# One program per engine across both attention halves and the experts, with the routed sums in PSUM

### What is the reference?

```python
xn = _layernorm(x)
# attention: 16 heads, horizon D = 64, bond width 16
disp, val = xn @ W_disp, xn @ W_val                       # per head
strain = windows(disp, D) - disp                          # (B, head, T, D, 16)
bond = (gelu(strain @ W_strain + rel_pos_emb @ W_pos) @ W_bond)
damage = sigmoid(gelu(strain @ W_dmg + b_dmg) @ W_dmg_out + b_dmg_out)
weights = softmax(where(mask, bond - 10 * damage, -inf))  # over the D positions
attn = einsum(weights, windows(val, D)) @ W_cproj
# experts: 160 of them, 8 per token
probs = sigmoid(xn @ router_w.T + expert_bias)
top_w, top_idx = top_k(probs, 8); top_w = 2.5 * top_w / (sum(top_w) + 1e-9)
routed = sum over the 8 of top_w * (silu(xn @ w_gate[e].T) @ w_down[e].T)
shared = silu(xn @ w_gate_shared.T) @ w_down_shared.T
out = x + attn + routed + shared
```

### Which lines change?

All three parts become functions that return one program per engine, and each engine runs them one after the other in a single block. The experts' buffers are views of the attention's item buffers (`u_dve`, `u_pool`), and their PSUM banks are the attention's. The last steps of the first half no longer finish: their softmax, values and projection are done in the first steps of the second half, behind the experts. The logits of the damage path get one bank instead of two (`ps_d`), so the tanh that reads it comes ahead of the gelu of item 1. The bank that is left (`ps_acc`) holds the routed sums, to which the stored part is added at the end of each pair; the first pair's sums move from item 3 of the next step to item 15 of the same, the second pair's from item 11 to item 7. On GpSimd the spread of the values moves from item 3 to 7, the add into y from item 5 to 12.

The diff, cut to its core and without the changes of indentation:

```diff
-        def attend(c, half):
+        u_dve = sb("u_dve", [P, 3, 8, TC])
+        u_pool = sb("u_pool", [P, 2, 8, TC])
...
+        ps_4 = ctx.enter_context(nc.psum_tensor("ps_4", [P, 4, TC], F32))
+        ps_here = ctx.enter_context(nc.psum_tensor("ps_here", [P, 2, TC], F32))
+        ps_2 = ctx.enter_context(nc.psum_tensor("ps_2", [P, 2, TC], F32))
+        ps_l, ps_d = ps_4[:, 0:2], ps_4[:, 2]
+        ps_acc = ps_4[:, 3].rearrange("p (j c) -> p j c", j=J)
+        ps_u = ps_2[:, 0]
+        ps_o = ps_2[:, 1, 0:J * HH * (HS + 1)].rearrange("p (j h e) -> p j h e", j=J, h=HH)
+        def attention(half):
-            ps_l = c.enter_context(nc.psum_tensor(f"ps_l_{half}", [P, 2, 2, TC], F32))
-            ps_here = c.enter_context(nc.psum_tensor(f"ps_here_{half}", [P, 2, TC], F32))
-            ps_o = c.enter_context(nc.psum_tensor(f"ps_o_{half}", [P, J, HH, HS + 1], F32))
-            ps_u = c.enter_context(nc.psum_tensor(f"ps_u_{half}", [P, TC], F32))
+            ROUND = 2 * TOPK + 1
...
-                for s, st in enumerate(("i", "is", "isa", "isat"), first):
+                for s, st in enumerate((("i", "ies", "iesa", "iesat"), ("isa", "iesaty", "iesat", "iesaty"))[half], first):
                     step(s, s // 2, s % 2, st)
                 with e.Fori(it0 + 2, it0 + NCH // 2 - 1) as it:
                     for par in range(2):
-                        step(it * 2 + par, it, par, ("isat", "isaty")[par])
-                for s, st in enumerate(("isat", "isaty", "sat", "aty", "t", "y"), end - 2):
+                        step(it * 2 + par, it, par, ("iesat", "iesaty")[par])
+                for s, st in enumerate((("iesat", "iesaty", "et"), ("iesat", "iesaty", "esat", "aty", "t", "y"))[half],
+                                       end - 2):
                     step(s, s // 2, s % 2, st)
...
# SyncE, end of the first half
+                if half == 0:
+                    chunk(0, 0, NCH // 2, rest=False)      # windows of the second half's first chunk
+                    for u in range(2):
+                        sp.wait_ge(scattered[u], 16 * NS * (NCH // 2))
+                    return
...
# GpSimd, the gathers
-                                pool.wait_ge(sum_round, NS * (s - first - 1) + 2 * TOPK * (j // 2 + 1))
+                            pool.wait_ge(sum_round, 2 * ROUND * (s - first - 1) + ROUND * (j // 2 + 1))
...
-                            if "a" in st and n == 3 and par == 0:
+                        if "a" in st and n == 7 and par == 0:
                                 spread(it - 1)
-                            if "y" in st and n == 5:
+                        if "y" in st and n == 12:
...
# ScalarE: the tanh, moved from behind the gelu of item n to ahead of it
+                        if n % 4 == 1 and ("i" in st if n > 1 else "e" in st):
+                            k = 4 * s + cgrp - 1
+                            act.wait_ge(item_done, 4 * k + 4)
+                            if some(k - 1):
+                                act.wait_ge(logits_in, k - 1)
+                            act.activation(tanh_sb[:, (cgrp - 1) % 2], ps_d[:], ACT.Tanh,
+                                           bias=hbout[:], scale=0.5).then_inc(tanh_done, 1)
...
# VectorE, the routed sums
+                    before = 2 * ROUND * (t - 1) + ROUND * pair
                         for m in range(2 * TOPK):
                             j = 2 * pair + m % 2
                             i = j * TOPK + m // 2
-                            if m >= 2:
-                                dve.wait_ge(sum_round, NS * (t - 1) + 2 * TOPK * pair + m - 1)
+                        if m < 2:
+                            dve.tensor_scalar(ps_acc[:, j, :], yg[:, i, :], gate_now[:, old, i:i + 1], None,
+                                              ALU.mult).then_inc(sum_round, 1)
+                        else:
+                            dve.wait_ge(sum_round, before + m - 1)
                             dve.scalar_tensor_tensor(
-                                out=acc[:, old, j, :], in0=yg[:, i, :], scalar=gate_now[:, old, i:i + 1],
-                                in1=acc[:, old, j, :], op0=ALU.mult, op1=ALU.add).then_inc(sum_round, 1)
+                                out=ps_acc[:, j, :], in0=yg[:, i, :], scalar=gate_now[:, old, i:i + 1],
+                                in1=ps_acc[:, j, :], op0=ALU.mult, op1=ALU.add).then_inc(sum_round, 1)
+                    if pair == 0:
+                        dve.wait_ge(base_in, 16 * t)
+                    dve.wait_ge(sum_round, before + ROUND - 1)
+                    dve.tensor_tensor(acc[:, old, 2 * pair:2 * pair + 2, :], ps_acc[:, 2 * pair:2 * pair + 2, :],
+                                      acc[:, old, 2 * pair:2 * pair + 2, :], ALU.add).then_inc(sum_round, 1)
...
-                            if half == 1 and "s" in st and n % 8 == 3:
-                                add_routed(s - first, 1 - par, n // 8)
+                        if half == 1 and "s" in st and n == 7 and some(s - first):
+                            add_routed(s - first, 1 - par, 1)
+                        if half == 1 and "i" in st and n == 15:
+                            add_routed(s - first + 1, par, 0)
...
+                if half == 1:
+                    dve.wait_ge(down_done, NBATCH)
+                    for u in range(BUF):
+                        dve.wait_ge(ys_stored[u], 16 * (NBATCH // BUF))
                     steps(dve, step)
...
# TensorE, the items
-                                if n % 4 < 2:
+                            if n % 4 == 0:
                                     if some(4 * s + cgrp - 1):
                                         pe.wait_ge(logits_in, 4 * s + cgrp - 1)
+                            if n % 4 == 1:
+                                if some(4 * s + cgrp):
+                                    pe.wait_ge(tanh_done, 4 * s + cgrp)
                                 pe.wait_ge(gelu_done, NI * s + n + 1)
                                 for d in range(8):
                                     q, g = (d0 + d) % 16 // 4, d % 4
-                                    last = pe.matmul(ps_l[32 * g:32 * g + 32, cgrp % 2, ty, :], wsel[:, ty, q, :],
+                                logit = ps_d if ty else ps_l[:, cgrp % 2]
+                                last = pe.matmul(logit[32 * g:32 * g + 32, :], wsel[:, ty, q, :],
                                                      item_buffer(n)[:, d, :], start=(q == 0), stop=(q == 3))
...
+        def experts():
+            xs, we, ys = (u_dve[:, b].rearrange("p b (i c) -> p b i c", c=C) for b in range(3))
+            xsT, sg, hs = (u_pool[:, 0, 2 * b:2 * b + 2, :] for b in range(3))
+            ps_x, ps_e = ps_here, ps_2
+            ps_z = ps_4[:].rearrange("p (u h) f -> p u h f", u=2)
...
# the experts' TensorE program (SyncE, ScalarE and GpSimd wait for item_done alone)
+                steps_done = NSTEP // 2
+                pe.wait_ge(sub_dve, (NI - NI // 4) * steps_done)
+                pe.wait_ge(logits_in, 4 * steps_done)
+                pe.wait_ge(tanh_done, 4 * steps_done)
+                pe.wait_ge(tokens_in, 4 * (steps_done - 1))
+                pe.wait_ge(band_copied, 8 * (steps_done - 2))
+                pe.wait_ge(o_scaled, steps_done - 2)
                     batches(pe, [(0, turn), (1, up), (2, down)])
...
+        first_half, expert_phase, second_half = attention(0), experts(), attention(1)
+        with nc.Block() as block:
+            @block.sync
+            def _(sp):
+                first_half.sync(sp)
+                expert_phase.sync(sp)
+                second_half.sync(sp)
...
```

More of the change, by code:

```diff
@@ L14 @@
+from collections import namedtuple
 from contextlib import ExitStack
@@ L735, in buffer_free @@
                 return n - 3
[L737 to L769, removed]
-                        sp.sem_inc(held, 1)
-                        if some(16 * u):
-                            sp.wait_ge(band_in, 16 * u)
-                            sp.sem_inc(held, 1)
[L774 to L780, removed]
-                        sp.sem_inc(held, 1)
[L782 to L799, removed]
-                        sp.sem_inc(held, 1)
[L801 to L828, removed]
-                        if some(16 * (t - 1)):
-                            sp.wait_ge(base_in, 16 * (t - 1))
-                            sp.sem_inc(held, 1)
-                        sp.dma_start(acc[:, 1 - par], chunk_rows(part_dram, t - 1)).then_inc(base_in, 16)
-                    def routed(it, par):
-                        if half == 0:
-                            load_rows(it, par)
-                            return
-                        t = 2 * it + par - first
-                        if some(t - 1):
-                            store_routed(t, par)
-                        if some(t):
-                            load_base(t, par)
-                    def chunk(b, tc, it):
-                        full = some(it - it0 - 1)
@@ L858, in chunk @@
```

(85 more changed lines are left out.)

928 lines of the change are left out of this document (476 added, 452 removed).

### Where does the old version spend its time?

One profiled execution on the slowest core, in us unless ns is written; L12 is line 12 of the kernel. 1 busy time (PEld: TensorE's weight loads), 2 busy tenths in 40 slices (PEclk: granted clock), 3 DMA queues, 4 the chain that ended last, 5 costly groups with the idle time before them and its releaser, 6 DMA issues. The chain is left out here.

```text
span 3706.8 us, 64220 instructions
## 1 busy us (share of the span) xinstructions
PE 2501.0 (67%) x21226; PEld 1211.9 (33%) x21226; DVE 2861.7 (77%) x4254; ACT 2500.9 (67%) x1716; POOL 2327.2 (63%) x1604
## 2 busy tenths in 40 slices
PE   4662666776676766767888885566666676667666
PEld 2441112222222222246666661122222222222224
DVE  6888988888888888822433337999999899989981
ACT  1111979988888888843333337878878877778883
POOL 1222888678787878823343437777777777667771
PEclk9886879888888898868999997878778877878885
DMA  6773122222222222226878872222222222222222
GB/s 247 284 277 129 38 78 84 90 88 85 68 86 86 84 97 76 77 89 195 243 243 244 242 241 74 70 78 73 81 70 84 71 82 76 75 82 78 77 69 88
DMA packets 366243, 435.33 MB, mean 117 GB/s; under 512 B 48673, under 2 KB 282993, under 8 KB 366066
## 3 DMA queue, kind: packets, MB, share of 16 engines
q1 hardware_dynamic: 284658, 278.53, 24.0%
q0 software_dynamic: 57216, 143.22, 11.6%
q10 hardware_dynamic: 24192, 11.02, 1.1%
HBM read 233.83 MB, written 198.77 MB: 117 GB/s over the span
## 5 line engine op out<-in xcount | busy, mean ns | idle before, releaser
L1069 DVE SCALAR_TENSOR_TENSOR u_dve<-s_win,rpos,ps_here 128x512 f32<-128x512 f32 x1792 | 1197.6, 740 | 213.4 <-PE ps_l L1153 107.6
L1153 PE MATMUL ps_l<-u_dve,wsel 128*32 128x512 f32 x6144 | 984.8, 770 | 392.6 <-ACT u_dve L993 186.1
L927 POOL TENSOR_TENSOR u_pool<-s_win 128x4096 f32<-128x4096 f32 x128 | 1021.7, 7982 | 7.5 <-DMA s_win<-s_dram 5.3
L993 ACT ACTIVATE u_dve<-u_dve 128x4096 f32<-128x4096 f32 x224 | 809.9, 3616 | 56.8 <-DVE u_dve L1069 56.7
L1064 DVE TENSOR_TENSOR u_dve<-s_win,ps_here 128x4096 f32<-128x4096 f32 x160 | 703.3, 4412 | 43.1 <-PE ps_l L1153 43.1
L915 POOL DMA_INDIRECT yg<-yslot_dram,slot_now x512 | 485.6, 948 | 285.7 <-issue 148.5
L906 POOL DMA_INDIRECT xslot_dram<-xr,slot_now x512 | 494.6, 966 | 147.0 <-issue 143.6
L991 ACT ACTIVATE u_pool<-u_pool,bdmg_sb 128x4096 f32<-128x4096 f32 x128 | 474.5, 3707 | 66.1 <-POOL u_pool L927 66.1
L991 ACT ACTIVATE u_dve<-u_dve,bdmg_sb 128x4096 f32<-128x4096 f32 x128 | 474.4, 3706 | 15.8 <-DVE u_dve L1064 15.5
L1153 PEld LDWEIGHTS ps_l<-u_dve,wsel 128*32 128x32 f32 x6144 | 194.8, 128 | 842.8 <-issue 549.8
L1014 ACT ACTIVATE at_sb<-ps_u 128x512 f32<-128x512 f32 x256 | 151.0, 590 | 375.3 <-PE ps_u L1216 301.7
(11 more groups left out here) (142 smaller groups left out, 3011.1 us busy)
## 6 DMA issues: line engine op xcount, KB each, us to landing
band<-band_dram SPq DMA_DIRECT2D x32, 2048.0 KB
xslot_dram<-zero SPq DMA_DIRECT2D x16, 2688.0 KB, 9.1
xs<-xslot_dram SPq DMA_DIRECT2D x168, 256.0 KB, 3.6
yslot_dram<-ys POOLq DMA_DIRECT2D x168, 256.0 KB, 3.2
band_dram<-ml SPq DMA_DIRECT2D x64, 512.0 KB
we<-in_w_expert SPq DMA_DIRECT2D x336, 64.0 KB, 2.8
s_win<-s_dram SPq DMA_DIRECT2D x64, 288.0 KB, 5.9
s_dram<-s_sb POOLq DMA_DIRECT2D x16, 1024.0 KB, 4.7
```

The source lines that it names most:

```text
L927: pool.tensor_tensor(item_buffer(n), windows(par, ty, d0, 8), s_win[:, par, ty, PAD:PAD + TC].unsqueeze(1).to_broadcast([P, 8, TC]), ALU.s ...
L993: act.activation(u, u, ACT.Gelu).then_inc(gelu_done, 1)
L1069: last = dve.scalar_tensor_tensor(out=item_buffer(n)[:, d, :], in0=s_win[:, par, ty, d0 + d + 1:d0 + d + 1 + TC], scalar=rpos[:, d0 + d:d0 ...
L1153: last = pe.matmul(ps_l[32 * g:32 * g + 32, cgrp % 2, ty, :], wsel[:, ty, q, :], item_buffer(n)[:, d, :], start=(q == 0), stop=(q == 3))
```

### What were the times without the change?

| | before |
|---|---|
| time, median of 3 | 3710.76 us |
| the profiled execution, time / span | 3708.35 us / 3706.8 us |
| busy: PE, DVE, ACT, POOL | 2501.0, 2861.7, 2500.9, 2327.2 us |
| 1200 to 1600 us (first half of attention): DVE, ACT, PE, POOL busy | 341.19, 351.60, 276.64, 327.39 of 400 us |
| 1600 to 1660 us: the same | 7.69, 16.90, 42.38, 4.94 of 60 us |
| 1720 to 2200 us (experts): the same; DMA share | 191.89, 177.31, 403.09, 192.67 of 480 us; 0.80 |
| 3000 to 3500 us (second half): the same | 457.92, 409.36, 335.09, 358.63 of 500 us |

### What did the forecast say?

VectorE was taken to bound the attention stages. From 3710.8 us, 65 and 6 us for the gaps before and after the experts and 75 for the routed sums were subtracted, giving about 3565 us, range 3490 to 3640.

### What happened to the run time?

Change in run time: -2.9%.

| | before | changed |
|---|---|---|
| time, median | 3710.93 us (4 runs, 3703.95 to 3714.79) | 3601.94 us (4 runs, 3597.64 to 3612.18) |
| ratio to before, 95% interval | | 0.9712 [0.9691, 0.9734] |
| span of the profiled execution | 3706.8 us | 3599.0 us |
| busy: PE, DVE, ACT, POOL | 2501.0, 2861.7, 2500.9, 2327.2 us | 2469.6, 2795.2, 2502.1, 2328.4 us |

A forecast was written before the change was run, and what follows sets the result against it.

The forecast's parts named there:

- The first seam: Between the first attention half's last logits and the first expert multiply: 98 us nearly idle, net 65 us saved.
- The second seam: Between the experts and the second attention half: VectorE's 13.37 us idle shrink to the last stores' landing, 6 us saved.
- The stalls of the routed sums: VectorE's routed sums in the second half: 82 us stalled by contention with GpSimd for SBUF; PSUM saves net 50 us.
- The allowance of 30 us: In the routed sums: 32 closing adds and slower PSUM access give back about 30 us.
- The order of the sums: At the head of each second-half step: first pair's sums cover VectorE's wait for ps_here, 16 steps, about 45 us.
- The first half of the attention: First attention stage: one bank less for damage logits makes the tanh wait ahead of a gelu; zero, within 15 us.
- The slow case of the forecast: Tanh blocks ScalarE by 1.3 us in each of 128 groups, PSUM sums gain nothing: about 3806 us; slower 0.05.

### Why the range held the time, and which step was off

The measured 3601.9 us lie in the forecast range of 3490 to 3640 us and 37 us above the figure of 3565. The time fell by 109 us for two reasons of nearly the same size. The last steps of the first half now finish beside items of the second half instead of alone: with every half drained again, in the same single block, the kernel took 3656.9 us, 55 us more than the changed one's 3601.9. And VectorE's routed sums no longer wait for GpSimd: the kernel before with nothing but two GpSimd operations moved took 3656.7 us, 52 us less than the 3708.9 of the kernel before beside it.

Where the missing 37 us went can be read by stretches of the two traces. The two seams were to save 71 us and saved 61.5 (74.7, less 13.2 given back in the first two steps behind them). The sums and their order were to save 75 and saved 56 (38.0, those 13.2, and 5.2 in the last step and its tail). The first half was to stay as it was and lost 10.5. The range was wide enough for all three. Term by term:

- **The first seam, forecast at 73 us saved and 8 given back.** The idle time between the last logits and the experts was to go from 98 us to 25. Right in mechanism, a little high. From the last logits of the first half to the experts' first multiply 84.0 us became 17.4. The row at 1595.92 us that the forecast started from is not the last logits, which come at 1610.14. The first two steps of the second half gave back 13 us instead of 8 (62.8 to 72.1 and 78.6 to 82.5 us). The kernel with every half drained puts the net at 55 us instead of 65. The barriers between the parts are not the cause; without them, but drained, the gap was 82.1 us.
- **The second seam, forecast at 6 us.** It gave 9.6 us: VectorE's gap from its last copy to its first subtract went from 14.1 to 4.5 us. The forecast expected to wait for the last stores to land; what went is the load of the second half's first windows, which was issued 6.5 us behind the last copy and is now issued before the experts.
- **The stalls of the routed sums, read as contention for SBUF with GpSimd, 82 us of them, and 50 us net to be won.** The mechanism was right: an operation with both inputs in SBUF was stretched to as much as 8.97 us by a GpSimd subtract of 8.2 us, and none in PSUM took over 0.356 us. But the forecast credited the PSUM alone, and overlooked that the two operations moved on GpSimd (the spread of the values and the add into y) remove most of the same stall, 82 us to 34, in the kernel before. Either edit is enough: with those two moved, PSUM brought only 17 us (the changed kernel with its sums back in SBUF at their old places took 3615.9 us, in PSUM at the same places 3599.0), and with PSUM, moving the two back cost 8 us by the medians (3610.4 us), not told apart from nothing. So the 50 us came nearly true, but the change would have had most of them without PSUM. The allowance of 30 us for closing adds and slower access was too high: 13.6 us of adds, and 348 ns against 342 for one sum.
- **The order of the sums, 45 us for covering the wait for `ps_here`.** This is the step that failed. The first pair of sums was moved to the head of a step, where VectorE waited 3.2 to 3.5 us for TensorE, to fill that wait. With the sums in PSUM the kernel took 3601.9 us with the new places and 3599.0 with the old ones: no gain. In 880 us of the second half the wait was 37.6 us with the old places and VectorE's waits for the items' matmuls 42.0; with the new places the first was gone and the second were 72.4. The wait was moved, not filled. The 16 steps at 3.16 or 3.54 us would even have been about 54 us, not 45. The forecast had allowed for such a shift, but only by cutting this and the term before it from 95 to 75 us, where the second half gave 56. That this cut came as near as it did is luck: it stands for a term of 45 us that was nothing. VectorE's being busy 91% of a stage didn't mean that a wait of its own could be filled; by its waits, the chain from VectorE over ScalarE and TensorE back to a free item buffer sets the pace as well, which was read and not tested by itself. In SBUF the new places were ruinous, 3717.8 us, as the sums then run into GpSimd's subtract.
- **The first half of the attention, taken as unchanged within 15 us.** The changed kernel's trace has it 10.5 us longer, inside the allowance, though five traces of the same program up to there differ by 7 us. The likely cause is the bank of the damage logits that was given up for the sums, with the tanh ahead of the gelu: that order alone, in the kernel before, with both banks, cost 30 us in all (3738.9 us against 3708.9), 13.5 of them in the first 15 steps by the trace. But with one bank the order made no difference (3608.9 us with the tanh behind, 3601.9 with it ahead), so in the changed kernel the single bank is the likelier cost. The changed kernel with its sums in SBUF at their old places took 3615.9 us, and with the second bank besides 3599.8, 16 us less by the medians and 25 by the ratios to the kernel before. PSUM brought 17. So bank and PSUM cancel at best. The slow case of the forecast, a tanh that costs 1.3 us in each of 128 groups, did not come.

What the change is worth by parts: about 55 us for the overlap and 52 for the routed sums' stalls, by GpSimd's order or by PSUM, which largely stand for the same thing; the rest comes out near zero. A kernel that keeps the overlap and GpSimd's order, but leaves the sums in SBUF, has the second bank, and puts the second pair of sums one item later, took 3575.6 us, 14 us less by the ratios (24 by the medians) than the same kernel without that shift. The stalls that the shift removes, 26 us in the second pairs, come back for 15 us in the first pairs, so a better order may be left to find; none was tried.

### What carries over to other kernels?

A mean far above the median of one instruction form (501 against 342 ns) is a stall inside the busy time; look for what another engine runs while the long ones run, and try first to move that. Here it cost two item numbers and gave 52 us, while the other memory cost a bank that was worth as much as it brought. When a change bundles several edits, cost the small ones too, and do not add two edits that remove the same stall. A wait that is filled on the busiest engine need not pay: here it came back as a wait for the next engine in the loop (37.6 us filled, 30.4 us more elsewhere). And compare kernels of different jobs by their ratios to a kernel that ran in both: 24 us by medians were 14 by ratios.

### What did the runs show of the hardware?

- A GpSimd subtract that starts after VectorE's sums have begun still stops them: sums begun at 2922.87 us, subtract from 2924.14 to 2932.29 us, and 12.72 us instead of 4.28 for the 16 operations. GpSimd's indirect DMA instructions (0.94 to 2.05 us each, one every 1.25 us) stretched none: a pair with four of them beside it, at 3619.40 us in the trace of before, took 4.30 us.
- Two interleaved chains of small dependent sums run in PSUM as fast as in SBUF: 14 operations in 3.71 us against 16 in 4.28, 0.27 us each. One operation takes 348 ns in PSUM and 342 in SBUF.
